# A running maximum in two stages for the first chunk of a graph-attention layer: 24 tiles weighed with an early maximum, 8 with the whole one, the two parts joined

## The diff under test

The maximum that steps 0 to 23 of chunk 0 use covers only the first 24 tiles of s2; the fourth group of h products comes behind the spread of that early maximum and the s1 rows. The whole maximum is formed during chunk 0. Steps 24 to 31 of chunk 0 and the later chunks use it. Their sums go to another half of PSUM than those of the first 24 steps, which ScalarE scales by `share` and saves in SBUF, and VectorE joins the two. The `y` of tiles 0 to 23 are then scaled by `drop`, before chunk 1. Two sums of x and the last copy of h move on ScalarE to behind the masks; own `r` rows also come back through DRAM (0.5 MB more). The inputs are cut into arrays of their own and the first loads are spread over two queues; the warm-up products have 256 columns, and there are 11 ahead of the weights in place of 7 with 512.

```diff
@@ constants
-WARMING = 7
+WARM = 2 * P
+WARMING, WARMING_ON = 11, 2
-CUT_AT, TURN_AT, TURNED_AT = 1, 2, 7
+EARLY = STEPS - TILES
+TOP_AT, CUT_AT, TURNED_AT, SHARE_AT, HSUM_AT = 7, 9, 13, 16, 27
+PE_TOP_AT, PE_TURN_AT, PE_HSUM_AT = 5, 10, 20
-PIECES = ((0, FIRST), (FIRST, ROWS), ...
+PIECES = ((0, HALF), (HALF, ROWS), ...
@@ gpsimd: ahead of the sum of x
+            pool.wait_ge(r_rows_ready, 1)
+            pool.dma_start(r_dram, r_turned_sb[:]).then_inc(r_stored, 16)
+            pool.wait_ge(r_stored, 16)
+            pool.dma_start(r[:, 0:ROWS], r_line[:, 0:ROWS].broadcast_to([P, ROWS])).then_inc(own_r_landed, 16)
+            pool.dma_start(r[:, ROWS:N], r_line[:, ROWS:N].broadcast_to([P, N - ROWS])).then_inc(r_landed, 16)
@@ scalar
             sum_of_x(0)
             sum_of_x(1)
-            sum_of_x(2)
             copy_h(1)
-            sum_of_x(3)
             copy_h(2)
-            copy_h(3)
...
+            def save_early():
+                act.wait_ge(log_drop_ready, 1)
+                nc.scalar.activation(drop[:], log_drop[:], ACT.Exp).then_inc(drop_ready, 1)
+                act.wait_ge(logs_ready, 4)
+                nc.scalar.activation(share[:], log_share[:], ACT.Exp, bias=log_drop[:]).then_inc(share_ready, 1)
+                act.wait_ge(share_ready, 1)
+                act.wait_ge(p_used, EARLY)
+                for n in range(TILES):
+                    e = nc.scalar.activation(early_sums[:, n, 0:YW], acc(1)[:, n, 0:YW], ACT.Copy, scale=share[:, n:n + 1])
+                e.then_inc(early_saved, 1)
+            def drop_y(group):
+                act.wait_ge(drop_ready, 1)
+                t = slice(group * TILES, (group + 1) * TILES)
+                nc.scalar.activation(y3[:, t, 0:YW], y3[:, t, 0:YW], ACT.Copy, scale=drop[:]).then_inc(y_dropped, 1)
...
+            def behind_chunk_0(s):
+                if s == BODY - 1:
+                    save_early()
+                    drop_y(0)
+            def behind_chunk_0_on(s):
+                if 1 <= s <= 2:
+                    drop_y(s)
...
             for c in range(1, CHUNKS):
-                turn_of_masks(c * TURNS)
-                turn_of_masks(c * TURNS + 1, c - 1)
+                turn_of_masks(c * TURNS, between=behind_chunk_0 if c == 1 else None)
+                turn_of_masks(c * TURNS + 1, c - 1, between=behind_chunk_0_on if c == 1 else None)
@@ vector: totals
+                if c == 0:
+                    dve.wait_ge(early_saved, 1)
+                    nc.vector.tensor_tensor(early_sums[:, :, 0:YW], early_sums[:, :, 0:YW], a[:, :, 0:YW], ALU.add).then_inc(early_joined, 1)
@@ tensor
+            for c in range(CHUNKS - 1):
+                sum_h(c)
+            pe.wait_ge(wa1_spread, 1)
...
             sum_rows(0)
+            sum_rows(1)
             pe.wait_ge(consts_set, 1)
             pe.wait_ge(peak_set, 2)
-            nc.tensor.matmul(max_ps, ones_sq[:], peak[:], start=True, stop=True).then_inc(max_spread, 1)
-            sum_rows(1)
-            pe.wait_ge(top_found, 1)
+            nc.tensor.matmul(early_max_ps, ones_sq[:], peak[:], start=True, stop=True).then_inc(early_max_spread, 1)
             sum_rows(2)
+            sum_h(CHUNKS - 1)
...
+                if k == EARLY:
+                    pe.wait_ge(top_found, 1)
+                    pe.wait_ge(r_rows_ready, 1)
+                    pe.wait_ge(hsum_copied, 1)
...
-            for c in range(CHUNKS):
+            for c in range(1, CHUNKS):
                 if c == 1:
-                    pe.wait_ge(hsum_copied, 1)
-                if c >= 2:
+                    pe.wait_ge(early_saved, 1)
+                    pe.wait_ge(y_dropped, 1)
+                else:
                     pe.wait_ge(num_ready, c - 1)
...
+                if c == 1:
+                    pe.wait_ge(y_dropped, EARLY // TILES)
```

More of the change, by code:

```diff
@@ L110, in gat_layer @@
         q = sb("q", [P, STEPS])
+        early_top = sb("early_top", [P, 1])
+        early_q_bias = sb("early_q_bias", [P, 1])
+        early_f_bias = sb("early_f_bias", [P, 1])
+        early_q = sb("early_q", [P, EARLY])
+        early_r = sb("early_r", [P, ROWS])
+        early_sums = sb("early_sums", [P, TILES, YS])
+        log_drop = sb("log_drop", [P, 1])
+        drop = sb("drop", [P, 1])
+        late_log = sb("late_log", [P, TILES])
+        early_log = sb("early_log", [P, TILES])
+        log_share = sb("log_share", [P, TILES])
+        share = sb("share", [P, TILES])
         r = sb("r", [P, N])
@@ L152, in last_sums_of, with h_sums, sums_of @@
             return ps[:, at:at + len(tiles) * LAST_SLOT].rearrange("p (n c) -> p n c", c=LAST_SLOT)
-        def sums_of(c, n):
+        def h_sums(c):
+            return acc(1 if c == 1 else 0)
+        def sums_of(c, k, n):
+            if c == 0 and k < EARLY:
+                return acc(1)[:, n]
             return last_sums_of(range(n, n + 1))[:, 0] if c == CHUNKS - 1 else acc(c)[:, n]
@@ L196, in gat_layer @@
         qf_ready = sem("qf_ready")
+        log_drop_ready = sem("log_drop_ready")
+        drop_ready = sem("drop_ready")
+        logs_ready = sem("logs_ready")
+        share_ready = sem("share_ready")
+        early_saved = sem("early_saved")
+        early_joined = sem("early_joined")
+        y_dropped = sem("y_dropped")
         s1_summed = sem("s1_summed")
@@ L208, in gat_layer @@
         h_summed = sem("h_summed")
-        h_copied = [sem("h_copied_even"), sem("h_copied_odd")]
+        h_copied = [sem(f"h_copied{c}") for c in range(CHUNKS)]
         y_ready = sem("y_ready")
@@ L261, in _ @@
         def _(sp):
-            for i, (lo, hi) in enumerate(PIECES):
-                sp.dma_start(xT[:, lo:hi], x_cols[:, lo:hi]).then_inc(xT_landed[i], 16)
+            sp.dma_start(weights[:], packed).then_inc(w_landed, 16)
+            for i, piece in ((1, x_next), (2, x_c1), (3, x_c2), (4, x_c3)):
+                lo, hi = PIECES[i]
+                sp.dma_start(xT[:, lo:hi], piece).then_inc(xT_landed[i], 16)
+            sp.dma_start(ident[:], identity).then_inc(ident_landed, 16)
             for k in range(PAIR):
@@ L414, in first_y @@
             def first_y(group):
-                act.wait_ge(qf_ready, 2)
-                act.wait_ge(h_copied[0], group // 4 + 1)
-                act.wait_ge(h_copied[1], 2)
+                if group * Y_GROUP >= EARLY:
+                    act.wait_ge(qf_ready, 2)
+                act.wait_ge(h_copied[group * Y_GROUP // TILES], 1)
                 for t in range(group * Y_GROUP, (group + 1) * Y_GROUP):
@@ L455, in turn_of_masks, with behind_turn_1, behind_turn_2 @@
                         exp_of_h(exp_of, exp_of, range(TILES))
[L456 to L461, removed]
+                    if between is not None:
+                        between(s)
+            def behind_turn_1(s):
+                if s == 0:
+                    first_y(2)
+                    whole_scores("rows")
+                if s == 1:
+                    whole_scores("columns")
+                    first_y(3)
+                if s == 2:
+                    sum_of_x(2)
+                if s == 3:
+                    first_y(4)
+            def behind_turn_2(s):
+                if s == 0:
+                    sum_of_x(3)
+                else:
+                    first_y(4 + s)
+            def behind_chunk_0(s):
[5 more added lines that the diff above has]
+                    drop_y(s)
+            turn_of_masks(1, between=behind_turn_1)
+            turn_of_masks(2, between=behind_turn_2)
+            turn_of_masks(3)
             for c in range(1, CHUNKS):
-                turn_of_masks(c * TURNS)
-                turn_of_masks(c * TURNS + 1, c - 1)
+                turn_of_masks(c * TURNS, between=behind_chunk_0 if c == 1 else None)
+                turn_of_masks(c * TURNS + 1, c - 1, between=behind_chunk_0_on if c == 1 else None)
                 with act.Fori(c * TURNS + 2, (c + 1) * TURNS) as turn:
@@ L479, in _ @@
                 for n in TAIL[g]:
-                    e = nc.scalar.activation(exp_h[:, n * P:(n + 1) * P], sums_of(c, n)[:, 0:P], ACT.Exp, scale=scale[:, n:n + 1])
+                    e = nc.scalar.activation(exp_h[:, n * P:(n + 1) * P], last_sums_of(range(n, n + 1))[:, 0, 0:P], ACT.Exp, scale=scale[:, n:n + 1])
                 e.then_inc(last_exp_ready, 1)
@@ L516, in _ @@
             copy_scores(1)
-            copy_scores(2)
[L518 to L521, removed]
+            dve.wait_ge(scores_copied, 2)
+            nc.vector.reduce_max(part_max[:, 0:1], s2[:, 0:2 * TILES], AX.X).then_inc(part_max_done, 1)
+            dve.wait_ge(part_max_done, 1)
+            dve.wait_ge(ident_landed, 16)
+            nc.vector.tensor_scalar(peak[:], ident[:], part_max[:, 0:1], None, ALU.mult).then_inc(peak_set, 1)
+            dve.wait_ge(h_summed, 3)
+            nc.vector.reduce_max(part_max[:, 1:2], h_sums(2)[:, :, P], AX.X).then_inc(part_max_done, 1)
+            dve.wait_ge(peak_set, 1)
+            dve.wait_ge(part_max_done, 2)
```

(131 more changed lines are left out.)

153 lines of the change are left out of this document (81 added, 72 removed).

## The program it belongs to

```python
h = x @ W                                   # x 4096x128
s1, s2 = h @ a[:128, 0], h @ a[128:, 0]
e = leaky_relu(s1[:, None] + s2[None, :], 0.2)
att = softmax(where(adj > 0, e, -1e12), axis=1)   # adj 4096x4096 int32, sparse
out = layernorm(x + elu(att @ h))
```

## The kernel as it stood

| what | value |
|---|---|
| median of the timed runs | 254.18 us |
| the profiled execution's own time | 254.94 us |
| its span on the core | 253.1 us |
| TensorE clock granted, mean | 0.995 |
| busy: PE, DVE, ACT, POOL | 244.0, 209.6, 148.7, 33.9 us |
| moved by DMA | 75.44 MB, mean 298 GB/s |

### Profiler output for the unedited kernel

The page is one execution under the profiler, slowest core; times in us unless marked ns, Lnnn a source line. Parts: engine busy times, 40 slices in busy tenths (PEclk is TensorE's granted clock), DMA queues, the critical chain, the costliest instruction groups (busy, mean ns, idle before and its releaser), DMA issues.

```text
span 253.1 us, 5601 instructions
## 1 busy us (share of the span) xinstructions
PE 244.0 (96%) x2136; PEld 239.6 (95%) x2136; DVE 209.6 (83%) x330; ACT 148.7 (59%) x140; POOL 33.9 (13%) x46
## 2 busy tenths in 40 slices
PE   8789999999999999999999999999999999999991
PEld 4759999999999999999999999999999999999991
DVE  1269888995699998997679998997679997998874
ACT  3789999853674963775630863776630863750352
POOL 0020001200003142000003132000003133000252
PEclk9999999999999999999999999999999999999997
DMA  6996999999999799999981199999991299600011
GB/s 209 364 427 250 427 368 355 416 407 413 425 421 422 284 410 414 328 377 426 396 319 69 67 370 432 337 404 425 391 325 73 54 388 400 238 6 0 0 54 32
DMA packets 12291, 75.44 MB, mean 298 GB/s; under 512 B 1377, under 2 KB 2417, under 8 KB 4081
## 3 DMA queue, kind: packets, MB, share of 16 engines
q1 hardware_dynamic: 10944, 69.74, 70.4%
q0 software_dynamic: 1184, 5.26, 5.1%
q10 hardware_dynamic: 144, 0.20, 0.3%
HBM read 73.07 MB, written 2.11 MB: 297 GB/s over the span
## 4 chain that ended last, share of the span: by engine, by line
PE 87%; DVE 4%; DMA 3%; issue 2%; ACT 2%; POOL 1%; SPq 0%; DVEq 0%; POOLq 0%
PE ps L803 85%; DMA xT<-x_cols 3%; PE ps L775 2%; DVE resid L723 1%; POOL rstd L347 1%; DVE stats L731 1%; DVE part_sum L717 1%; ACT exp_h L480 0%; ACT r L389 0%; ACT res L489 0%; DVE moments L735 0%; SPq L263 0%; DVE p_ring L555 0%; DVE num L711 0%; POOL minus_mean L343 0%
## 5 line engine op out<-in xcount | busy, mean ns | idle before, releaser
L803 PE MATMUL ps<-y,p_ring 128*128 (+1 forms) x1984 | 223.5, 275 | 0.8 <-ACT y L401 0.4
L803 PEld LDWEIGHTS ps<-y,p_ring 128*128 128x128 f32 x1984 | 222.3, 192 | 1.8 <-ACT y L401 0.8
L548 DVE SCALAR_TENSOR_TENSOR p_ring<-r,q,mask_ring 128x1024 f32<-128x1024 f32 x120 | 152.7, 1320 | 19.6 <-PE ps L803 12.3
L412 ACT ACTIVATE mask_ring<-adj_ring 128x2048 bf16<-128x2048 int32 x62 | 116.9, 1905 | 52.0 <-DVE p_ring L548 39.1
L314 POOL TENSOR_TENSOR h_new<-num,scale 128x1024 f32<-128x1024 f32 x3 | 8.4, 2798 | 106.7 <-issue 76.1
L427 ACT ACTIVATE exp_h<-h_new 128x1024 f32<-128x1024 f32 x3 | 3.2, 1059 | 24.7 <-POOL h_new L314 24.7
L620 DVE TENSOR_SCALAR res<-resid,moments,rstd 128x128 f32<-128x128 f32 x25 | 6.8, 341 | 5.4 <-POOL rstd L327 4.7
L401 ACT ACTIVATE y<-y 128x128 f32<-128x128 f32 x32 | 10.3, 392 | 0.0
L475 ACT ACTIVATE open_h<-ps 128x128 f32<-128x128 f32 (+1 forms) x6 | 1.9, 309 | 13.2 <-DVE floored L701 13.2
L775 PEld LDWEIGHTS ps<-weights,xT 128*128 128x128 f32 x64 | 7.3, 191 | 1.8 <-DMA xT<-x_cols 1.5
L775 PE MATMUL ps<-weights,xT 128*128 128x130 f32 x64 | 7.6, 278 | 1.3 <-DMA xT<-x_cols 1.3
(11 more groups left out here) (78 smaller groups left out, 70.7 us busy)
## 6 DMA issues: line engine op xcount, KB each, us to landing
adj_ring<-adj SPq DMA_DIRECT2D x63, 1024.0 KB, 7.4
x_sb<-x_rows POOLq DMA_DIRECT2D x4, 512.0 KB, 12.1
xT<-x_cols SPq DMA_DIRECT2D x3, 512.0 KB, 7.4
r<-r_dram POOLq DMA_DIRECT2D x1, 1536.0 KB, 11.1
out<-res POOLq DMA_DIRECT2D x3, 512.0 KB, 6.9
adj_ring<-adj SPq DMA_DIRECT2D x2, 512.0 KB, 10.0
xT<-x_cols SPq DMA_DIRECT2D x1, 384.0 KB, 4.2
out<-res SPq DMA_DIRECT2D x5, 64.0 KB, 1.6
```

The costliest lines, as they stand in the source:

```text
L412: nc.scalar.activation(mask_ring[:, s], adj_ring[:, s], ACT.Relu, scale=OPEN).then_inc(mask_ready, 1)
L548: nc.vector.scalar_tensor_tensor(p_tile, rows, q_col, m, ALU.max, ALU.min).then_inc(p_ready, 1)
L803: m = nc.tensor.matmul(sums_of(c, n)[:, 0:YW], p_of(c, k)[:, n * P:(n + 1) * P], y_tile, start=(first and slot == 0), stop=True, skip_grou ...
```

## Expected

TensorE was taken to bound the kernel, so only its idling or added work moves the end: 254.2 - 1.0 + 4.6 = 257.8 us; predicted 257.6 us, range 253.6 to 260.6.

## On the chip

Run time went up by 1.9%.

The changed kernel takes 259.72 us (median of 4 runs, 257.14 to 260.56) against 254.32 us before: ratio 1.0194, 95% interval 1.0164 to 1.0224. It is slower by about 5 us. The profiled execution took 260.56 us, the slowest of the four, with a span of 258.7 us; that of the kernel before took 254.94 us.

The account below looks back on a forecast made before the run.

Parts of the forecast that it names:

- a new gate ahead of chunk 1: Before chunk 1, TensorE waits for ScalarE's saving and rescaling, open at about 79.5 us: about 4.6 us standing still.
- the clock behind the pause: After the wait before chunk 1, pace stays 1.79 us a step as before; no further loss was priced.
- the gain at the start: Before the first products, most of 1.2 us TensorE idling recovered, one spread of a maximum (0.2 us) added: about 1.0 us gained.
- The durations taken from other instructions: ScalarE's work behind unit 19's mask: two exponentials 0.5 us, eight PSUM reads 2.5 us, one y pass 1.06 us.
- transfers set the mask: Unit 19's mask waits for its adjacency block; own r rows add 0.5 MB, 1.2 us: mask from about 73.5 us.
- The slack: After chunk 0, the join on VectorE (some 1.2 us) and the later rescaling were claimed to cost no time.

## Review

### Why the prediction was right, and where its sum was off

The prediction said: slower, 257.6 us in a range of 253.6 to 260.6, since the change gains 1.0 us at the start and loses 4.6 us at a new gate ahead of chunk 1. The measured 259.72 us lies in the range and on that side. The gate was foreseen and priced 0.7 us too high. What missed were the clock behind the pause, put at nothing, and the gain at the start.

**The main cause.** The change makes TensorE wait, at the border of chunks 0 and 1, until ScalarE has scaled and saved the sums of the first 24 steps and rescaled y, and this work comes too late. With all of it left out (the saving, the rescalings, the join and the waits) and everything else of the change kept, the kernel took 254.14 us, against 259.72 with it and 254.32 before. In the changed kernel's trace TensorE stood still for 3.90 us, and the granted clock was 0.50 when it went on.

**The gate's own length.** Forecast: the last mask ahead of that work (unit 19, steps 6 and 7 of chunk 1) at about 73.5 us, the gate open at 79.5, a pause of 4.6 us. Measured: the mask at 73.30, the gate at 78.8, a pause of 3.90 us. The durations taken from other instructions held: eight reads of PSUM took 2.19 us for 2.5 forecast, one pass over eight y tiles 1.21 us for 1.06, and the two exponentials about 0.4 for 0.5. That transfers set the mask held too: with the 0.5 MB load of chunk 0's own r rows left out the mask ran at 71.71 us in the trace, which is of that kernel's fastest execution (256.49 us), and the median was 258.53 us. The page "DMA: Bandwidth & Descriptors" of the Trainium skill says, in its section "Issuing engines are not separate DMA queues", that transfers started by different engines run on the same DMA engines and interleave; the trace agrees: with the GpSimd queue's load left out, the SyncE queue's block came 1.6 us earlier.

**The term that was missing: the clock.** The step that failed was that nothing but the pause itself is lost, as a step takes 1.79 us before and after the change. The pace was not the same. After the 3.9 us pause the granted clock was at the lower level (1.2 GHz) for some 5 us, and the next 256 instructions took 31.2 us in place of 28.7: 2.5 us more, in the slowest of four executions. The pause is the cause: when it was filled with products of constants, the clock stayed at 1.00. With the two later rescalings moved ahead as well, that kernel took 258.46 us, 1.3 us under the changed kernel. In the traces of two other variants, with pauses of 0.90 and 1.78 us, the clock didn't fall. The page "TensorE: Matmul & The Clock Gate" of the Trainium skill states in "What's actually happening" that TensorE's clock is gated by how busy the engine has been, at half rate from idle; the trace agrees with its 0.50 and 1.00.

**The start.** Forecast: 1.0 us gained. One trace of each kernel shows just that: the turning of r, one product behind step 10, at 36.95 us against 37.95. The medians don't: with the joining left out the kernel took 254.14 us against 254.32, a gain of 0.2 us that can't be told from zero. The start moves by more than that from execution to execution: over eight traces of kernels with the changed start and warm-up, the turning of r stood between 36.79 and 38.20 us. It did not decide the outcome either, as the gate ahead of chunk 1 opens at a time that transfers and ScalarE set, and a TensorE that comes earlier waits longer. The start is also less than it could be: the new warm-up (11 products of 256 columns for 7 of 512) left TensorE slow over the first h products, 7.47 us for 48 instructions. With the joining left out and the old warm-up put back the kernel took 252.91 us, 1.4 under the kernel before.

**The sum by the medians.** The 5.4 us lost are 0.2 gained with the joining left out (254.14), 4.3 lost when the gate is there and its pause filled (258.46), and 1.3 more when the pause is left empty and the later rescalings come later (259.72). The forecast had -1.0, 4.6 and nothing for the third, which add up to its 257.8; it then gave 257.6.

**The slack.** Forecast: the join on VectorE and the later rescalings fall into slack. In the changed kernel they did: the last rescaling ended at 88.67 us, and TensorE, which waits for it ahead of step 8 of chunk 1, did not stop. But the pause had made part of that slack. Behind it VectorE had to wait 1.12 us until TensorE freed a tile, and GpSimd's h_new (chunk 0's output rows), behind which those rescalings stand, ran in that gap and took 1.90 us. With only the pause filled h_new took 6.39 us and TensorE stood still for 1.53 us at that second wait; the kernel took 259.68 us. With the saving moved three masks earlier the first pause vanished, h_new took 6.39 us, the second and third rescaling behind it held TensorE for 6.0 us, and the kernel took 263.1 us. With those two moved ahead as well it took 257.77 us: the end of chunk 0's work came 9 us later than before, and tiles ran short. So an open gate alone does not restore the time. Whether some other order of the joining work reaches the 252.9 us that is left without it was not tried.

### What to carry to other kernels

Work that joins two partial results costs its place in the queue of the engine that does it, more than its duration: find what that engine waits for just ahead of it, and when. Price a pause of TensorE as its length plus the slow products behind it, read at the granted clock. And before a gate is moved earlier, ask what the pause gave the other engines; here it hid a second gate and a shortage of tiles. Last, don't read a gain of 1 us at the start from one trace of each kernel.

### What the runs showed of the hardware that was not expected

- h_new on GpSimd, the same operation on the same shape, took 1.90 us in the changed kernel, 2.79 in the kernel before, and 6.39 where VectorE weighed four tiles of 1.2 us in a row (4.86 us, from 83.25 to 88.11 us with the saving three masks earlier). The page "SBUF — State Buffer" of the Trainium skill says in "SBUF: two separate sides" that of a VectorE instruction with two SBUF inputs and a GpSimd instruction that reads SBUF, whichever starts first has the shared pair of ports for its whole instruction, and the other waits. The rows agree that one waits for the other: the h_new of 6.39 us ended at 89.87, 1.76 us behind the last of the four tiles, and the tile that VectorE began at 82.75 in the changed kernel, inside h_new, took 2.00 us in place of 1.29. They also show more: GpSimd seems to have waited for all four tiles and not for one, which no run here takes apart. The row of the kernel before:

```profile
79.85 2.79 POOL L314 TENSOR_TENSOR h_new<-num,scale 128x1024 f32<-128x1024 f32 x1 [30.55 <-DVE num L592]
```

- The clock column of the windows says 1.00 for 4.9 to 8.3 us in the changed kernel, while TensorE put through 16 instructions in these 3.4 us with no pause; the kernel before took 2.02 us for its first 16. At the very start of an execution the pace has to be read from the counts.
- The start is not the same in each execution: over eight traces the turning of r moved by 1.4 us.
